# Edge-bucket passes of a four-layer graph network: units of four buckets, unrolled, with float32r segment sums

**Trace summary.** The page is one execution under the profiler, slowest core; times in us unless marked ns, Lnnn a source line. Parts: engine busy times, 40 slices in busy tenths (PEclk is TensorE's granted clock), DMA queues, the critical chain, the costliest instruction groups (busy, mean ns, idle before and its releaser), DMA issues. The chain is left out here.

```text
span 2692.1 us, 52281 instructions
## 1 busy us (share of the span) xinstructions
PE 2176.3 (81%) x19408; PEld 1624.0 (60%) x19408; DVE 1410.7 (52%) x2807; ACT 776.4 (29%) x1183; POOL 194.3 (7%) x169
## 2 busy tenths in 40 slices
PE   0066699999957999978999999859999983655597
PEld 0044355555524655648999999749999962222254
DVE  3089467676752444453333333354454445999901
ACT  5000355555531111233333333342222234000000
POOL 0034001010101221110000000100000000000000
PEclk6588799999978999989999999979999986899899
DMA  3000111111136665523222222014333301000054
GB/s 106 13 0 0 45 55 64 58 58 64 52 61 200 197 188 175 186 62 102 83 83 82 83 83 83 21 42 135 115 116 115 115 21 41 28 0 0 0 159 123
DMA packets 148672, 216.36 MB, mean 80 GB/s; under 512 B 13390, under 2 KB 109363, under 8 KB 148183
## 3 DMA queue, kind: packets, MB, share of 16 engines
q1 hardware_dynamic: 148568, 214.97, 25.6%
HBM read 179.49 MB, written 35.44 MB: 80 GB/s over the span
## 5 line engine op out<-in xcount | busy, mean ns | idle before, releaser
L1793 PE MATMUL ps<-area 128*128 128x128 bf16 (+1 forms) x7500 | 463.2, 220 | 18.7 <-DVE area L1039 17.8
L1718 PE MATMUL ps<-area 128*128 128x512 bf16 (+1 forms) x3000 | 417.0, 301 | 54.6 <-DMA area<-a_d 48.9
L1793 PEld LDWEIGHTS ps<-area 128*128 128x128 bf16 x7500 | 443.8, 98 | 22.0 <-issue 18.1
L1718 PEld LDWEIGHTS ps<-area 128*128 128x128 bf16 x3000 | 233.2, 99 | 233.7 <-issue 61.2
L1049 DVE TENSOR_TENSOR area<-iota,slotc 128x640 f32<-128x640 f32 x250 | 206.2, 825 | 314.2 <-PE ps L1822 225.6
L1637 PE MATMUL ps<-area 128*128 128x385 f32 x900 | 327.3, 504 | 0.0
L1822 PE MATMUL ps<-area 128*128 128x128 f32 x2500 | 306.0, 278 | 0.0
L1822 PEld LDWEIGHTS ps<-area 128*128 128x128 f32 x2500 | 288.9, 192 | 0.0
L1161 DVE TENSOR_SCALAR area<-iota,kw 128x512 bf16<-128x512 f32 (+2 forms) x900 | 266.8, 379 | 6.3 <-PE ps L1954 5.9
L887 DVE TENSOR_TENSOR area<-iota_b,slotc 128x640 bf16<-128x640 bf16 x250 | 190.6, 819 | 132.6 <-PE ps L1646 132.5
L1637 PEld LDWEIGHTS ps<-area 128*128 128x128 f32 x900 | 161.7, 191 | 156.5 <-issue 64.0
(11 more groups left out here) (170 smaller groups left out, 1930.3 us busy)
## 6 DMA issues: line engine op xcount, KB each, us to landing
area<-a_d SPq DMA_DIRECT2D x100, 800.0 KB, 4.6
area<-rows_sage SPq DMA_DIRECT2D x125, 320.0 KB, 3.4
area<-rows_mlp SPq DMA_DIRECT2D x125, 320.0 KB, 3.4
a_d<-area SPq DMA_DIRECT2D x25, 800.0 KB, 3.4
e_d<-area SPq DMA_DIRECT2D x25, 192.0 KB, 3.4
tab_a<-area SPq DMA_DIRECT2D x15, 320.0 KB, 2.4
acc<-e_d SPq DMA_DIRECT2D x15, 320.0 KB, 5.0
area<-flat_d SPq DMA_DIRECT2D x150, 9.0 KB
```

The costliest lines, as they stand in the source:

```text
L1718: last = pe.matmul(ps[:, at_ps + k:at_ps + k + width], parts[:, q * CB + s, part, :], ring[r][:, s, k:k + width], start=(q == 0 and s == 0 ...
L1793: last = pe.matmul(z_at(f, j), ohT[f][:, side_of, j, :], parts(i * CB + j, part), start=(opens and part == 0 and j in (0, 4)), stop=(close ...
```

**Old kernel.**

- time, median of 3 runs: 2693.95 us (2692.38 to 2697.27)
- the profiled execution's own time: 2693.79 us
- its span in the trace: 2692.1 us
- granted TensorE clock, mean of the span: 0.911
- PE (TensorE matmul) busy: 2176.3 us (81%)
- DVE busy: 1410.7 us (52%)
- ACT busy: 776.4 us (29%)
- POOL (GpSimd) busy: 194.3 us (7%)
- L1402 ACT, absolute values of a unit, 128x640 f32 from PSUM: 125 times, mean 704 ns
- L1396 ACT, copy of a unit's far rows, 128x640 f32 from PSUM: 125 times, mean 698 ns
- L1793, gathers of both passes, first and last start: 1221.2 and 2177.7 us

**Computes.**

```python
# L1: h = relu(layernorm(x)), then
h = features @ W_neigh.T + b_neigh
h_src = h[src]
edge_feats = jnp.abs(h[dst] - h_src)
new_h = jnp.concatenate([h_src, edge_feats], axis=-1) @ W_edge.T + b_edge
seg_sum = jax.ops.segment_sum(new_h, dst, num_segments=n)
...
# L2: row, col = src, dst
m_in = jnp.concatenate([x[row], x[col]], axis=-1)
m = jax.nn.relu(m_in @ w_m1 + b_m1) @ w_m2 + b_m2
agg = jax.ops.segment_sum(m, col, num_segments=x.shape[0])
```

**Modification.** Both passes are unrolled, and a unit has four buckets (157 units, the last of one bucket), numbered through without regard to destination blocks. PSUM banks of gathered rows, one-hots and message tiles are threefold; the row loads have three buffers in place of five. The operands of the sums change sides: the slot one-hots, now float32r, are stationary, and the moving operand is a row of float32r pieces. An upper half is written by ACT (rounded to float32r), and the lower half is what is left of the f32 value: DVE subtracts the upper half from PSUM with a scalar_tensor_tensor. In the distance pass the moving operand has 512 columns (upper and lower half of the far rows, and of the distances); for the distances ACT takes the absolute value twice, and the subtraction is GpSimd's. In the message pass it has 256 columns. The sums of a block now have slots on partitions: DVE adds the two halves, TensorE transposes, and ACT copies into `acc`. The message pass on DVE starts when the sage phase is done on all engines. In the diff the removed functions, which stand in the kernel above, are left out.

```diff
+QB = 4
+BUCKETS = NB * NB
+UNITS = -(-BUCKETS // QB)
+ROWBUFS = 3
...
+        ohseg = [sb(f"ohseg{k}", [128, QB, 128], F32R) for k in range(3)]
+        sb("under_msg", [128, T0 - W0 - 3072 - 3 * QB * 128])
+        msg = [sb(f"msg{k}", [128, QB, 4, 128], F32R) for k in range(3)]
...
...
+        rb = [cut(W0 + 512 * k, QB * 2 * 128, dt=BF16) for k in range(ROWBUFS)]
+        ohT_flat = [cut(W0 + 1536 + 512 * k, QB * 2 * 128, dt=BF16) for k in range(3)]
+        ohT = [v.rearrange("p (q a k) -> p q a k", a=2, k=128) for v in ohT_flat]
+        hneg = [cut(W0 + 4608 + 192 * k, 3, 128, dt=BF16) for k in range(2)]
+        far_off = [cut(W0 + 4992 + 512 * k, QB, 128) for k in range(2)]
+        both_rows = {"sage": [cut(G0 + 256 * k, 2, 128) for k in range(2)],
+                     "mlp": [cut(W0 + 6016 + 128 * k, 1, 128) for k in range(2)]}
...
+        def need(eng, signal, n):
+            if n > 0:
+                eng.wait_ge(signal, n)
+        def buckets(u):
+            return [(j, *divmod(q, NB)) for j, q in enumerate(range(QB * u, min(QB * u + QB, BUCKETS)))]
+        def runs(u):
+            out_runs = []
+            for j, b, s in buckets(u):
+                if s == 0 or not out_runs:
+                    out_runs.append([j, 0, b, s])
+                out_runs[-1][1] += 1
+            return out_runs
+        def last_unit(b):
+            return (b * NB + NB - 1) // QB
+        def first_unit(b):
+            return b * NB // QB
+        def ended(u):
+            return [b for b in range(NB) if last_unit(b) == u]
+        def z_bank(u, n=QB):
+            return ps[:, 512 * (u % 3):512 * (u % 3) + 128 * n]
+        def sum_bank(b, width):
+            return ps[:, 1536 + 512 * (b % 2):1536 + 512 * (b % 2) + width]
+        turn_bank = ps[:, 2560:2816]
...
             def load_bucket_rows(p):
...
+                for u in range(UNITS):
+                    n = len(buckets(u))
+                    need(sp, b_oht[p], u - ROWBUFS + 1)
+                    sp.dma_start(rb[u % ROWBUFS][:, 0:256 * n], rows_d[p][QB * u:QB * u + n, :, :].rearrange("q k p -> (q k p)")
+                                 .unsqueeze(0).to_broadcast([128, 256 * n])).then_inc(rb_in[p][u % ROWBUFS], 16)
...
+            def rest_of_distance(u):
+                n = len(buckets(u))
+                pool.wait_ge(g_abs, u + 1)
+                need(pool, b_seg["sage"], u - 2)
+                pool.sem_inc(passed, 1)
+                pool.tensor_tensor(msg[u % 3][:, 0:n, 3, :], far_off[u % 2][:, 0:n, :], msg[u % 3][:, 0:n, 2, :].bitcast(F32),
+                                   ALU.subtract).then_inc(b_lo["sage"], 1)
             with pool.If(unfitting == 0):
-                pool.sem_inc(passed, 1)
+                phase_done(pool, "gcn2")
+                for u in range(UNITS):
+                    rest_of_distance(u)
...
...
+            def slot_ones_T(p, u):
+                if u < UNITS:
+                    n = len(buckets(u))
+                    dve.wait_ge(rb_in[p][u % ROWBUFS], (u // ROWBUFS + 1) * 16)
+                    need(dve, g_diff if p == "sage" else b_z[p], u - 2)
+                    dve.tensor_scalar(ohT_flat[u % 3][:, 0:256 * n], rb[u % ROWBUFS][:, 0:256 * n], iota_p[:, 0:1], None,
+                                      ALU.is_equal).then_inc(b_oht[p], 1)
+            def negative(b):
+                if b < NB:
+                    need(dve, g_diff, last_unit(b - 2) + 1 if b >= 2 else 0)
+                    dve.tensor_scalar(hneg[b % 2], g_q[:, b, :, :], -1.0, None, ALU.mult).then_inc(g_neg, 1)
+            def low_half(made, signal, u, func):
+                n = len(buckets(u))
+                dve.wait_ge(made, u + 1)
+                dve.scalar_tensor_tensor(out=msg[u % 3][:, 0:n, 1, :], in0=z_bank(u, n).rearrange("p (q f) -> p q f", f=D),
+                                         scalar=0.0, in1=msg[u % 3][:, 0:n, 0, :].bitcast(F32), op0=func,
+                                         op1=ALU.subtract).then_inc(signal, 1)
+            def slot_ones(p, u):
+                need(dve, b_seg[p], u - 2)
+                for j, n, b, s in runs(u):
+                    if p == "sage":
+                        at_slots = slotc[:, s:s + n, b:b + 1]
+                    else:
+                        at_slots = slotc[:, b, NB + s:NB + s + n].unsqueeze(2)
+                    ins = dve.tensor_tensor(ohseg[u % 3][:, j:j + n, :], iota[:, 0:128].unsqueeze(1).to_broadcast([128, n, 128]),
+                                            at_slots.to_broadcast([128, n, 128]), ALU.is_equal)
+                ins.then_inc(b_oseg[p], 1)
+            def sums_out(p, b):
+                width = 512 if p == "sage" else 256
+                dve.wait_ge(b_seg[p], last_unit(b) + 1)
+                need(dve, b_turn[p], b - 1)
+                halves = sum_bank(b, width).rearrange("p (a h f) -> p a h f", h=2, f=D)
+                dve.tensor_copy(both_rows[p][b % 2][:, 0:width // 256, :], halves[:, :, 0, :]).then_inc(b_add[p], 1)
+                dve.wait_ge(b_add[p], 2 * b + 1)
+                dve.tensor_tensor(both_rows[p][b % 2][:, 0:width // 256, :], both_rows[p][b % 2][:, 0:width // 256, :],
+                                  halves[:, :, 1, :], ALU.add).then_inc(b_add[p], 1)
+            def distance_pass():
+                negative(0)
+                negative(1)
+                slot_ones_T("sage", 0)
+                slot_ones_T("sage", 1)
+                low_half(g_hd, g_lo, 0, ALU.add)
+                for u in range(UNITS):
+                    slot_ones_T("sage", u + 2)
+                    if u + 1 < UNITS:
+                        low_half(g_hd, g_lo, u + 1, ALU.add)
+                    slot_ones("sage", u)
+                    for b in ended(u - 2):
+                        sums_out("sage", b)
+                        negative(b + 2)
+                sums_out("sage", NB - 1)
+            def message_pass():
+                slot_ones_T("mlp", 0)
+                slot_ones_T("mlp", 1)
+                for u in range(UNITS):
+                    slot_ones_T("mlp", u + 2)
+                    low_half(b_msg["mlp"], b_lo["mlp"], u, ALU.max)
+                    slot_ones("mlp", u)
+                    for b in ended(u - 2):
+                        sums_out("mlp", b)
+                sums_out("mlp", NB - 1)
             with dve.If(unfitting == 0):
                 phase_done(dve, "gcn2")
-                bucket_pass("sage")
+                distance_pass()
...
             with dve.If(unfitting == 0):
-                bucket_pass("mlp")
+                phase_done(dve, "sage")
+                message_pass()
...
...
+            def upper_half(made, signal, p, u, k, func):
+                if u < UNITS:
+                    n = len(buckets(u))
+                    act.wait_ge(made, u + 1)
+                    need(act, b_seg[p], u - 2)
+                    act.activation(msg[u % 3][:, 0:n, k, :], z_bank(u, n).rearrange("p (q f) -> p q f", f=D), func)\
+                       .then_inc(signal, 1)
+            def distance(u):
+                n = len(buckets(u))
+                need(act, b_lo["sage"], u - 1)
+                act.activation(far_off[u % 2][:, 0:n, :], z_bank(u, n).rearrange("p (q f) -> p q f", f=D), ACT.Abs).then_inc(g_abs, 1)
+            def turned_sums(p, b):
+                n = 2 if p == "sage" else 1
+                act.wait_ge(b_turn[p], b + 1)
+                act.activation(acc[:, 0:n, 128 * b:128 * b + 128], turn_bank[:, 0:128 * n].rearrange("p (a k) -> p a k", a=n),
+                               ACT.Copy).then_inc(b_out[p], 1)
+            def distance_pass():
+                upper_half(b_z["sage"], g_hd, "sage", 0, 0, ACT.Copy)
+                for u in range(UNITS):
+                    upper_half(b_z["sage"], g_hd, "sage", u + 1, 0, ACT.Copy)
+                    upper_half(g_diff, b_msg["sage"], "sage", u, 2, ACT.Abs)
+                    distance(u)
+                    for b in ended(u - 4):
+                        turned_sums("sage", b)
+                turned_sums("sage", NB - 1)
+            def message_pass():
+                for u in range(UNITS):
+                    upper_half(b_z["mlp"], b_msg["mlp"], "mlp", u, 0, ACT.Relu)
+                    for b in ended(u - 4):
+                        turned_sums("mlp", b)
+                turned_sums("mlp", NB - 1)
             with act.If(unfitting == 0):
-                far_rows(0, 0, 0)
-                over_blocks(act, sage_block)
-                act.wait_ge(b_out["sage"], after(NB - 1))
+                distance_pass()
+                act.wait_ge(b_out["sage"], NB)
                 act.sem_inc(full, 1)
...
...
+            def gather(u, side_of, parts, opens, closes):
+                for j, b, s in buckets(u):
                     for part in range(3):
-                        last = pe.matmul(z_at(f, j), ohT[f][:, side_of, j, :], parts(i * CB + j, part),
```

(169 more changed lines are left out.)

**Predicted.** TensorE was taken to bound both passes before the change, DVE after it. Distance 470 instead of 499 us and message 329 instead of 358 gain 58, longer starts take back about 8: 2644 us, range 2585 to 2715.

**Outcome.** Faster: a run takes 3.5% less time than it did.

The kernel takes 2600.43 us (median; 2599.36 to 2601.74), where the kernel before takes 2695.39 us beside it: a ratio of 0.9649, 95% interval 0.9632 to 0.9666, or 95 us less. The profiled execution's span is 2599.0 us.

The account below looks back on a forecast made before the run.

Parts of the forecast that it names:

- The main cause: Both passes, TensorE-bound: cheaper products cut TensorE's four buckets from 3.2 to 2.3 us (distance) and 2.3 to 1.9 (message).
- a float32r column costs what a bf16 column costs: TensorE's products in both passes: no float32r price was at hand, so 58 ns for 128 columns was taken.
- the 3100 that the prediction gave for float32r columns as dear as f32 columns: Strongest slower case: units of 4.9 and 3.2 us in the passes, kernel about 3100 us; slower had chance 0.20.
- 470 us forecast: Distance pass: 157 units give 455 us, plus 15 for the 25 sums, 470 instead of 499.
- DVE bound it at 2.9 us a unit: Distance pass: DVE's three operations, 1.95 us with gaps, plus about 1 us from GpSimd, make 2.9 us a unit.
- 1 us a unit by which GpSimd: Distance pass: the added GpSimd subtraction slows DVE's operations running beside it, about 1 us a unit.
- the other bound that the prediction named in passing: Distance pass: the chain distance, distance, subtraction, sums asks for nearly the same as DVE's 2.9 us a unit.
- The second term: Distance pass: 15 us for the 25 block sums, added to the units' 455 us.
- 329 us were forecast: Message pass, without GpSimd work: 157 x 2.0 + 15 = 329 us instead of 358.
- DVE at 2.0 us a unit: Message pass: DVE's one-hots, transposed one-hots and new low half set the unit, 2.0 us.
- The 8 us for longer starts of the passes: Starts of the passes: longer starts take back about 8 of the 58 us gained.
- the next bound, DVE: Both passes: once products are cheaper, DVE becomes the neighbour, at 2.9 us a unit (distance) and 2.0 (message).

**Why the direction was right and the forecast gain too small.**

Forecast was 2644 us (2585 to 2715), 50 us less than before; measured are 2600.43 us, 95 less.

**The main cause was forecast and is shown.** Before, both passes were TensorE's work alone, busy for 497.6 of 499 and 357.5 of 358.5 us. Per bucket the change replaces two f32 products of 128 columns (one in the message pass), 0.22 us each, by one float32r product of 512 (256) columns. The prediction assumed that a float32r column costs what a bf16 column costs, 0.23 us for 512. Measured from start to start, it was 0.253 us for 512 columns and 0.14 for 256, about 0.44 ns for one more column ((0.253 - 0.14) / 256). With the type alone set back to f32 the product of 512 columns took 0.872 us and the kernel 3119.88 us, near the 3100 that the prediction gave for float32r columns as dear as f32 columns. With the whole new structure, but plain f32 operands of 256 and 128 columns and no halves, the kernel took 2695.52 us, 1.0012 of the kernel before. So the 95 us come from the float32r column's price; unrolling, unit size, buffers and the exchanged operands bring none by themselves. Float32r operands in the old loop were not run, so how much of the 95 us would come without the new structure is not shown.

The Trainium skill, in "VectorE: DVE Perf Modes", section on the TRN2 errata, has a TensorE row of max(60, 6 + columns) cycles at 2.4 GHz, 216 ns for 512 columns. The float32r product measured 253 ns at a granted clock of 0.99 and the f32 product 872 ns, so the measurement decides: the row is near for the one type and not for the other.

**The distance pass was mis-sized, 470 us forecast and 438 measured.** The forecast had DVE bound it at 2.9 us a unit and add the block sums; two terms failed. The first is 1 us a unit by which GpSimd, running beside DVE, was to slow it. With the change DVE was busy for 311 us of the pass, 1.98 us a unit, and its one-hots took 0.687 us, as without GpSimd (0.690): of 138 only 2 started while GpSimd ran, and of 155 transposed ones 14. What set the unit was the other bound that the prediction named in passing: gathers, two absolute values on ACT, the subtraction, then the sums, 3.0 us of chain where TensorE had 2.34 us of other work. TensorE waited on GpSimd 76 times, 43.6 us in all, and the units took 3.15 and 2.34 us, for the most part in turn. With the sums one unit later that wait was 0.7 us, but only 15 us were gained: now 57 of the one-hots met a GpSimd operation under way, they took 1.06 us on average, DVE was busy for 375 us, and TensorE waited for it 33.5 us. With GpSimd's subtraction left out as well, the pass took 373 us and the kernel 2541.95 us. So the slowing of DVE is real, but it was not the bound of this kernel; it stood behind the chain. The second term is 15 us for the 25 block sums, added on top of DVE's units; DVE had the room: TensorE waited for them once, 1.0 us. With the sums one unit later the room was gone, and TensorE waited about 2 us behind every second block's sums.

The Trainium skill, in "GPSIMD Engine Reference", section "Specifications", says that GpSimd's SBUF interfaces are shared with VectorE, with contention for DVE instructions that have two SBUF inputs or use a two-port mode. The traces with later sums agree: the one-hots with two SBUF inputs went from 690 ns without GpSimd to 1056 beside it and the bf16 one-hots from 486 to 648, while the low half, which reads PSUM and one SBUF tensor, stayed at 683 to 690. In the traces it was the order of starts that decided: an operation of the first two kinds that started during GpSimd's ended 0.55 or 0.29 us after it, and one that started first was not slowed, while GpSimd's took up to 1.8 us instead of 1.27.

**The message pass came out as forecast by luck.** 329 us were forecast and 327.5 measured, by other terms. The forecast had DVE at 2.0 us a unit and 15 us for the block sums. Measured: TensorE sets the unit at 1.88 us, 295 us in all; DVE needs 1.60, since a following DVE instruction starts before the record of the one ahead of it ends (0.48 + 0.68 + 0.68 is 1.84). Most of the rest lies at the block ends: ACT stood behind its copy of a block's sums for 91.2 us, and TensorE waited 21.6 us for the late one-hots. With the copies three units later in ACT's order those waits were 2.5 and 0.5 us and the kernel took 2576.22 us, 24 less than with the change.

**The 8 us for longer starts of the passes did not come.** All stages outside the two passes changed by 1 us together. The miss adds up: 61 us gained in the distance pass where 29 were forecast, 31 in the message pass for 29, and about 1 outside for a loss of 8, 43 us in all. So the direction rests on the price of a float32r column, which the prediction took from bf16 (0.23 us for 0.253 measured); the next bound, DVE, was wrong in both passes.

**What to carry to other kernels.**

Where f32 matmuls bound a stage, splitting the f32 operand into a rounded upper half and a rest and running both as one wide float32r operand can pay although the columns double: here a bucket's products went from 0.45 to 0.25 us and from 0.22 to 0.14. Price them by columns and type. Then look for what stands next: a chain of small operations over several engines needs a lag that covers its length (3.0 us here, where one unit gave 2.34), and work given to GpSimd can hold up DVE's operations that start behind it. A copy that waits for the end of a block belongs later in its engine's order, or it holds the next unit's work behind it.

**What the runs showed of the hardware beyond expectation.**

- The float32r product is one TensorE record and the f32 product two (1250 and 2500 records for 1250 products). One more column costs 0.44 ns in float32r and 1.67 ns in f32 ((0.872 - 0.445) / 256), 3.8 times as much.
- DVE instructions in a row overlap by about 0.08 us each: 1.84 us of records took 1.60 us.
- A DVE operation with two SBUF inputs slows beside GpSimd, one that takes one of them from PSUM doesn't (1056 and 683 ns in the same pass, sums one unit later).
- The slowing goes by the order of starts. In that pass 57 of the 59 one-hots that started during a GpSimd subtraction ended 0.54 to 0.55 us after it, and all 25 such transposed one-hots 0.28 to 0.29 us after it; the other two had started within 0.05 us of GpSimd and kept their 0.67 us.
